# Delta-rule layer with a 4-bit MLP: unpacking, short-convolution scalings, silu and row norms placed in other slots of the hand-written order

## The chip, the cores and the metric

One Trainium2 chip, all 8 of its cores; the kernel is one program on every core. The metric is the device time of the slowest core in microseconds (us). The kernel before takes 962.96 us (median of 3 runs, 962.07 to 963.48). Engines are named as in the profile: PE is TensorE, DVE VectorE, ACT ScalarE, POOL GpSimd, SP SyncE.

## The reference, cut to what matters

Four layers run one after the other: a Mamba mixer with experts, a gated delta rule with a 4-bit MLP as gate, linear attention with experts, and latent attention with experts. The change touches the second alone:

```python
# 8 key heads, 16 value heads of 128 wide, sequence of 512 per batch row
fused_qkv = x @ w_qkv.T
conv_out  = causal depthwise convolution of 4 taps over the sequence
q, k, v   = silu(conv_out) split; q, k = l2_norm(q), l2_norm(k)
ctx, _    = gated_delta_rule(q, k, v, beta, alpha)   # per head, a state of 128x128
s         = silu(x @ w_gate.T) * rms_norm(ctx) * rms_w @ w_out.T
g = silu( (gelu(x @ Wg.T) * (x @ Wu.T)) @ Wd.T )     # Wg, Wu, Wd unpacked from 4 bits
x = x + s * g
```

## The kernel before, in words

`delta_rule_and_mlp` handles the 16 value heads in four **turns** (`gi` 0 to 3, also called groups) of 4 value and 2 key heads. In the trace of core 2 the turns' main parts end near 271, 403, 535 and 661 us, and the stage ends near 692 us. Each engine has one stream of instructions, written out by hand; streams meet only in semaphores, so an instruction that waits holds up everything behind it on its own engine. The sequence is cut into 4 chunks of 128.

A turn has these parts:

- **Start.** ACT does `silu(i)` and `square(i)` on the 4 query and key tiles (L1484, L1488), PE sums the squares over the partitions (`squares`, L1238), ACT takes ln and exp of them (`norms`, L1588 and L1591), DVE multiplies (`norm`, L1985), and PE makes the products of keys with keys and queries (`gram`, L1172). From turn 1 on, PE also runs the four down products of the MLP of the turn before (`mlp_down`, L1262), and DVE adds them up (`sum_down`, L1870, L1873). DVE then builds the matrices (`build_l`, `build_a`).
- **First pair** and **second pair**: the triangular matrices of chunks 0 and 1, then of 2 and 3, are inverted in 7 levels `s` (`inverse`). A level is on PE two transposes and products, a product that waits for DVE's `dr_W` (L1210 waits for L1842), and on DVE a subtraction (L1855). What else a level carries stands in `middle_...` and `beside_...`. The second pair carries the MLP's up products, the recurrence of chunks 0 and 1 (`key_state`, `solve`, `read_and_grow` on PE; `residue`, `grow`, `gate` on DVE; `solved`, `read` on ACT) and the unpacking of the next turn's weights.
- **Tail**: the recurrence of chunks 2 and 3, the row norms of the outputs (`out_norm`: PE, then ACT; `gated` on DVE, L1937), the output products (`out`, L1348) and their sums (`add`, L1944, L1947), and the first steps of the next turn: `decay_rows`, `decays`, `project` (L1146), `tap` (ACT, first tap of the convolution, L1480) and `conv` (DVE, three more taps, L1794).

The 4-bit weights of a turn come in 6 **units**. A unit is `take_unit` on DVE (2 instructions, L234 and L235), `unpack_unit` on ACT (3, L244 to L246) and `finish_unit` on POOL (5, L255 to L265). Two buffers: unit n can be taken, and unpacked, only once POOL is done with unit n-2. `out(c)` on PE waits for `gated(c)` and, to have its bank free, for `add(c-1)`, both on DVE. ACT holds one table of functions at a time; `natural_log_exp_and_others` serves ln and exp, another serves silu.

## Time and profile before

| | before |
|---|---|
| median of 3 runs | 962.96 us |
| the profiled execution | 961.69 us |
| its span on the slowest core, core 2 | 960.0 us |
| spans of the eight cores | 950.4 to 960.0 us |
| mean granted PE clock, the two dies | 0.942 and 0.946 |
| busy: PE, DVE, ACT, POOL | 83%, 67%, 51%, 29% |

The profiled execution is 1.3 us under the median of the runs, and 1.7 us of it lie outside core 2's span. In the rows of a timeline the columns are: start (us from the span's start), duration of the merged group (us), engine, line, operation, written tile and read tiles, form, count, and in brackets the idle time of that engine just before and what ended it. In the rows on waits: who waited, at which line, for whom, total us, times, longest. In windows: the stretch, its length, busy us (count) of PE, PE's weight loads, DVE, ACT and POOL, then the granted clock, the DMA share and GB/s.

### The profile page before, as it was taken

What the parts mean: (1) busy time and instruction counts of PE and PEld (TensorE: products, weight loads), DVE (VectorE), ACT (ScalarE), POOL (GpSimd) and SP (SyncE); (2) the same over time, 40 slices, a digit from 0 to 9 for tenths busy, and PEclk for the clock granted to TensorE, in tenths of its full rate; (3) what the DMA queues carried; (4) which work ended last, traced back from release to release, by engine and by line L of the source; (5) the groups of instructions that cost most, each with busy time, mean ns of one, the idle gap of its engine ahead of it and who ended that gap; (6) DMA issues with size and microseconds to landing.
All of it is one profiled execution on the core that took longest, in us unless ns stands there. A gap on an engine that the chain in (4) does not pass through costs nothing. (4 is left out here: it accounts for less than half of the span.)

```text
span 960.0 us, 12556 instructions; the slowest of 8 cores (950.4 to 960.0 us)
## 1 busy us (share of the span) xinstructions
PE 800.3 (83%) x4083; PEld 596.3 (62%) x4083; DVE 643.4 (67%) x1429; ACT 485.0 (51%) x970; POOL 282.6 (29%) x354
## 2 busy tenths in 40 slices
PE   4699845788888799987898887999665899799998
PEld 1344423557875568755587755798554688766777
DVE  5999986688645877745877558764432566668872
ACT  4765625665456565647564565634221333444552
POOL 0264402469750464810648504600020000000000
PEclk9989987699999999999999999999977799899999
DMA  7000012003000002000030030000067900200000
GB/s 185 24 1 0 1 41 75 1 1 111 23 1 23 1 21 91 23 1 23 0 112 23 1 85 12 2 1 1 1 181 275 295 1 1 96 3 1 1 1 12
DMA packets 17441, 42.00 MB, mean 44 GB/s; under 512 B 7392, under 2 KB 8960, under 8 KB 15328
## 3 DMA queue, kind: packets, MB, share of 16 engines
q1 hardware_dynamic: 15712, 30.86, 10.6%
q0 software_dynamic: 1664, 10.34, 3.3%
q8 instruction: 33, 0.54, 0.2%
q14 instruction: 32, 0.26, 0.1%
HBM read 36.67 MB, written 0.26 MB: 38 GB/s over the span
## 5 line engine op out<-in xcount | busy, mean ns | idle before, releaser
L1794 DVE SCALAR_TENSOR_TENSOR dr_qkv<-bank,dr_cw,dr_qkv 128x511 f32<-128x511 f32 (+2 forms) x96 | 71.2, 747 | 7.8 <-ACT dr_qkv L1480 5.6
L1210 PE MATMUL bank<-dr_W,dr_X 128*128 128x128 f32 x384 | 53.1, 281 | 23.7 <-DVE dr_W L1842 23.7
L1542 ACT ACTIVATE dr_X<-bank 128x256 f32<-128x256 f32 x96 | 35.5, 382 | 71.1 <-PE bank L1196 71.0
L1210 PEld LDWEIGHTS bank<-dr_W,dr_X 128*128 128x128 f32 x384 | 47.9, 191 | 37.2 <-DVE dr_W L1842 33.7
L1146 PE MATMUL bank<-xn_fm,dr_wq 128*128 128x512 f32 x128 | 63.1, 621 | 3.0 <-DVE dr_A L1825 3.0
L1674 POOL TENSOR_SCALAR_AFFINE_SELECT dr_L<-dr_L 128x512 f32<-128x512 f32 x16 | 10.2, 636 | 169.0 <-DVE dr_L L1812 169.0
L544 POOL TENSOR_TENSOR ma_dbx<-ma_u,ma_b_row 128x512 f32<-128x512 f32 x32 | 43.1, 1353 | 53.1 <-DVE ma_h L646 34.7
L1701 POOL COPY dr_Lc<-dr_L 128x256 f32<-128x256 f32 x96 | 53.2, 609 | 8.6 <-PE bank L1200 8.6
L779 PE MATMUL bank<-e_part,e_w 128*128 128x512 f32 (+1 forms) x200 | 54.5, 419 | 0.4 <-DVE shared L945 0.4
L1348 PE MATMUL bank<-dr_wo,dr_o 128*128 128x256 f32 x128 | 33.6, 408 | 16.6 <-DVE dr_o L1937 16.6
L646 DVE TENSOR_TENSOR_SCAN ma_h<-ma_da,ma_dbx 128x512 f32<-128x512 f32 x32 | 45.6, 1424 | 1.5 <-POOL ma_dbx L544 0.4
L363 PE MATMUL bank<-ma_hc,ident 128*128 128x512 f32 x64 | 35.9, 645 | 11.3 <-DVE ma_hc L611 11.3
L779 PEld LDWEIGHTS bank<-e_part,e_w 128*128 128x128 f32 (+1 forms) x200 | 38.6, 202 | 9.2 <-DVE shared L945 1.3
L1842 DVE TENSOR_TENSOR dr_W<-bank,dr_same 128x256 f32<-128x256 f32 x96 | 37.7, 416 | 8.0 <-PE bank L1200 7.2
L1348 PEld LDWEIGHTS bank<-dr_wo,dr_o 128*128 128x128 f32 x128 | 24.5, 199 | 25.1 <-DVE dr_o L1937 20.7
L852 ACT ACTIVATE e_hp<-shared 128x512 fp32r<-128x512 f32 (+1 forms) x25 | 15.8, 633 | 45.8 <-DVE shared L945 45.8
L1146 PEld LDWEIGHTS bank<-xn_fm,dr_wq 128*128 128x128 f32 x128 | 23.5, 198 | 24.2 <-issue 19.8
L2407 POOL MEMSET mla_wv<- 128x512 f32 x1 | 0.5, 526 | 121.3 <-POOLq L49 121.3
L1855 DVE TENSOR_TENSOR dr_Yb<-dr_Ya,bank 128x256 f32<-128x256 f32 x48 | 20.2, 422 | 21.7 <-PE bank L1210 21.2
L1172 PE MATMUL bank<-dr_qkv 128*128 128x128 f32 x128 | 22.0, 334 | 14.5 <-DVE dr_qkv L1985 14.5
L1480 ACT ACTIVATE dr_qkv<-bank,dr_cw 128x512 f32<-128x512 f32 x32 | 22.1, 689 | 23.8 <-PE bank L1146 23.3
L940 DVE TENSOR_TENSOR shared<-shared,bank 128x512 f32<-128x512 f32 (+1 forms) x25 | 17.2, 687 | 23.6 <-PE bank L779 21.8
(392 smaller groups left out, 2268.7 us busy)
## 6 DMA issues: line engine op xcount, KB each, us to landing
e_w<-in_e_w POOLq DMA_DIRECT2D x4, 1328.0 KB, 16.5
dr_wq<-in_dr_wq SPq DMA_DIRECT2D x4, 1024.0 KB, 6.5
e_w<-in_e_w POOLq DMA_DIRECT2D x1, 2560.0 KB, 25.2
e_w<-in_e_w SPq DMA_DIRECT2D x1, 2048.0 KB, 13.3
dr_wg<-in_dr_wg SPq DMA_DIRECT2D x4, 512.0 KB, 8.0
dr_wo<-in_dr_wo SPq DMA_DIRECT2D x4, 512.0 KB, 3.9
mla_wo<-in_mla_wo SPq DMA_DIRECT2D x1, 2048.0 KB, 11.1
mla_wqn<-in_mla_wqn SPq DMA_DIRECT2D x1, 1536.0 KB, 9.4
```

Source lines behind the costliest of these rows:

```text
L363: pe.matmul(y_ps[k][:], ident[:], hc[:, i % 4, :], start=(n == 0), stop=(n == NS - 1)).then_inc(sig["y_used"], 1)
L544: pool.tensor_tensor(dbx[:, i % 4, :], u[:, k, :], b_row[:, n % 3, :], ALU.mult).then_inc(sig["dbx"], 1)
L646: dve.tensor_tensor_scan(h[:, i % 2, :], da[:, i % DA, :], dbx[:, i % 4, :], 0.0, ALU.mult, ALU.add).then_inc(sig["h"], 1)
L779: last = pe.matmul(out, l, r, start=(q == 0), stop=(q == len(terms) - 1))
L1146: last = pe.matmul(ps[TILE[i]][:], wq[:, k, i * P:(i + 1) * P], xn_fm[:, k, :], start=(k == 0), stop=(k == K2 - 1))
L1210: last = pe.matmul(ps[WB[j]][:, HW + q * P:HW + (q + 1) * P], X[:, j, q, :], W[:, j, of_pair(q)], start=True, stop=True)
L1348: last = pe.matmul(out_cols, o[:, c % 2, h, :], wo[:, h, :], start=(h == 0), stop=(h == HG - 1))
L1480: act.activation(qkv[:, i, :], ps[TILE[i]][:], ACT.Copy, scale=cw[:, i, 3:4]).then_inc(sig["tap0"], 1)
L1542: act.activation(X[:, j].rearrange("p q n -> p (q n)"), ps[XB[j]][:, 0:HW], ACT.Copy).then_inc(sig["xt"], 1)
L1701: pool.tensor_copy(Lc[:, j, s - 1, :].rearrange("p (h n b) -> p h n b", h=HG, n=1 << s), L[:, c].rearrange("p h (b two n) -> p h two n b", ...
L1794: ins = dve.scalar_tensor_tensor(out=qkv[:, i, n:], in0=ps[TILE[i]][:, 0:S - n], scalar=cw[:, i, 3 - n:4 - n], in1=qkv[:, i, n:], op0=ALU. ...
L1842: dve.tensor_tensor(blocks(W[:, j]), blocks(ps[WB[j]][:, 0:HW]), bc(same[s - 1][:], 2, 1 << s), ALU.mult).then_inc(sig["w"], 1)
```

## The change

No instruction is added or taken away, save that a table load of ACT falls elsewhere. The same work is put into other slots:

- **Second pair.** DVE took unit `s` in level `s` (0 to 5) and ACT unpacked unit `s-1` in level `s` (1 to 6). Now DVE takes units 0 to 3 in levels 0, 2, 3, 5 and ACT unpacks units 0 to 2 in levels 1, 3, 4. Levels 1 and 4 on DVE carry no unit.
- **Tail, units.** DVE takes unit 4 after `gated(1)` and unit 5 after `gate(2)`. ACT unpacks unit 3 after `out_norm(0)`, unit 4 after `read(2)`, unit 5 after `read(3)`.
- **Tail, order on DVE.** `gated(0)` comes ahead of `decayed_keys(2)`, `gated(1)` ahead of `add(0)`, `grow(2)` and `gate(2)`. The third tap of `conv(1)` comes after `gated(3)`. In the last turn this order holds too, with `sum_down(3, 0)` between `gated(1)` and `add(0)`.
- **Tail, next turn's steps on ACT.** `silu` and `square` of tiles 0 and 1 come around `tap(3)`, so the table for silu is loaded ahead of `tap(3)`.
- **Start.** PE runs `mlp_down(0)`, `squares(0)`, `squares(1)`, `mlp_down(1)`, `squares(2)`, `squares(3)`, `mlp_down(2)`, `mlp_down(3)` in place of the alternation down, squares four times over. On DVE `sum_down` 0 and 1 come first, 2 after `norm(1)`, 3 after `norm(3)`, and `build_l(0)` after that, no longer between `norm(1)` and `norm(2)`.

```diff
--- before.py
+++ after.py
@@ -1385,9 +1385,12 @@
                         decay_rows(0, 1)
                     pe.wait_ge(sig["e_row"], at("e_row", 2))
                     for i in range(QK):
-                        if gi:
-                            mlp_down(gi - 1, i)
+                        if gi and i % 2 == 0:
+                            mlp_down(gi - 1, i // 2)
                         squares(i)
+                    if gi:
+                        mlp_down(gi - 1, 2)
+                        mlp_down(gi - 1, 3)
                     if gi:
                         pe.wait_ge(sig["y"], at("y", 0))
                     decay_rows(gi, 2)
@@ -1479,12 +1482,12 @@
                         act.wait_ge(sig["proj"], at("proj", i + 1))
                         act.activation(qkv[:, i, :], ps[TILE[i]][:], ACT.Copy, scale=cw[:, i, 3:4]).then_inc(sig["tap0"], 1)
 
-                    def silu(i):
+                    def silu(i, at=at):
 
                         act.wait_ge(sig["conv"], at("conv", i + 1))
                         act.activation(qkv[:, i, :], qkv[:, i, :], ACT.Silu).then_inc(sig["silu"], 1)
 
-                    def square(i):
+                    def square(i, at=at):
 
                         act.wait_ge(sig["silu"], at("silu", i + 1))
                         if i >= 2:
@@ -1576,7 +1579,7 @@
                         tap(3)
                         decays(0, 0)
                         decays(0, 1)
-                    for i in range(QK):
+                    for i in range(2 if gi else 0, QK):
                         silu(i)
                         square(i)
                     act.preload_act_table_set("natural_log_exp_and_others")
@@ -1631,19 +1634,23 @@
                         elif s == 6:
                             read(1)
                             gelu(7)
-                        if s >= 1 and gi + 1 < NG:
-                            unpack_unit(act, packed, gi + 1, s - 1)
+                        if s in (1, 3, 4) and gi + 1 < NG:
+                            unpack_unit(act, packed, gi + 1, (1, 3, 4).index(s))
 
                     inverse(0, beside_first)
                     inverse(1, beside_second)
                     more, then = gi + 1 < NG, counts(gi + 1)
                     act.preload_act_table_set("natural_log_exp_and_others")
                     out_norm(0)
+                    if more:
+                        unpack_unit(act, packed, gi + 1, 3)
                     solved(2)
                     out_norm(1)
                     if more:
                         decays(gi + 1, 0)
                     read(2)
+                    if more:
+                        unpack_unit(act, packed, gi + 1, 4)
                     out_norm(2)
                     solved(3)
                     if more:
@@ -1651,12 +1658,17 @@
                         tap(0, then)
                     read(3)
                     if more:
+                        unpack_unit(act, packed, gi + 1, 5)
                         tap(1, then)
                     out_norm(3)
                     if more:
                         decays(gi + 1, 1)
                         tap(2, then)
+                        silu(0, then)
                         tap(3, then)
+                        square(0, then)
+                        silu(1, then)
+                        square(1, then)
                 gates_of_row(act, nv, gate_, lambda t: acc[:, t, :], lambda t: act.wait_ge(nv["acc"], CH * (NG - 1) + t + 1))
 
             @block.gpsimd
@@ -1787,10 +1799,11 @@
                     be = be_all[:, gi, :]
                     dve.memset(state[:], 0.0).then_inc(sig["s"], 1)
 
-                    def conv(i, at=at):
-
-                        dve.wait_ge(sig["tap0"], at("tap0", i + 1))
-                        for n in (1, 2, 3):
+                    def conv(i, at=at, taps=(1, 2, 3)):
+
+                        if taps[0] == 1:
+                            dve.wait_ge(sig["tap0"], at("tap0", i + 1))
+                        for n in taps:
                             ins = dve.scalar_tensor_tensor(out=qkv[:, i, n:], in0=ps[TILE[i]][:, 0:S - n], scalar=cw[:, i, 3 - n:4 - n],
                                                            in1=qkv[:, i, n:], op0=ALU.mult, op1=ALU.add)
                             if n < 3:
@@ -1964,8 +1977,8 @@
                             grow(1)
                             gate(1)
                             hidden(7)
-                        if gi + 1 < NG and s < NU:
-                            take_unit(dve, packed, gi + 1, s)
+                        if gi + 1 < NG and s in (0, 2, 3, 5):
+                            take_unit(dve, packed, gi + 1, (0, 2, 3, 5).index(s))
 
                     if gi == 0:
                         gates()
@@ -1985,15 +1998,17 @@
                         dve.tensor_tensor(qkv[:, i, :], qkv[:, i, :], ps[TILE[i]][:], ALU.mult).then_inc(sig["norm"], 1)
 
                     if gi:
-                        for t in range(CH - 1):
-                            sum_down(gi - 1, t)
+                        sum_down(gi - 1, 0)
+                        sum_down(gi - 1, 1)
                     norm(0)
                     norm(1)
                     if gi:
-                        sum_down(gi - 1, CH - 1)
-                    build_l(0)
+                        sum_down(gi - 1, 2)
                     norm(2)
                     norm(3)
+                    if gi:
+                        sum_down(gi - 1, 3)
+                    build_l(0)
                     build_l(1)
                     build_a(0)
                     build_a(1)
@@ -2001,14 +2016,18 @@
                     inverse(1, beside_second)
                     more, then = gi + 1 < NG, counts(gi + 1)
                     residue(2)
+                    gated(0)
                     decayed_keys(2)
-                    gated(0)
-                    grow(2)
-                    gate(2)
+                    gated(1)
+                    if more:
+                        take_unit(dve, packed, gi + 1, 4)
                     if not more:
                         sum_down(gi, 0)
                     add(0)
-                    gated(1)
+                    grow(2)
+                    gate(2)
+                    if more:
+                        take_unit(dve, packed, gi + 1, 5)
                     residue(3)
                     add(1)
                     if not more:
@@ -2022,10 +2041,12 @@
                     gate(3)
                     add(2)
                     if more:
-                        conv(1, then)
+                        conv(1, then, (1, 2))
                     else:
                         sum_down(gi, 3)
                     gated(3)
+                    if more:
+                        conv(1, then, (3,))
                     add(3)
                     if more:
                         conv(2, then)
```

## Rows read from the trace of the kernel before

**Rows 1.** Waits of PE, 145 to 700 us, core 2: total us, times, longest.

```profile
PE bank L1210 <- DVE dr_W L1842: 23.7, 17, 2.7
PE bank L1348 <- DVE dr_o L1937: 16.6, 11, 2.7
```

**Rows 2.** Waits of PE in the second pairs of turns 0, 1, 2 (core 2).

```profile
PE bank L1210 <- DVE dr_W L1842: 4.8, 3, 2.0
...
PE bank L1210 <- DVE dr_W L1842: 3.6, 3, 1.7
...
PE bank L1210 <- DVE dr_W L1842: 3.8, 3, 1.7
```

**Rows 3.** Timeline of DVE, second pair of turn 2: start, us, line, [idle before].

```profile
505.13 1.48 DVE L235 TENSOR_SCALAR nv_sg<-nv_code 128x512 int32<-128x512 int32 x1
506.54 0.74 DVE L1842 TENSOR_TENSOR dr_W<-bank,dr_same 128x256 f32<-128x256 f32 x2
...
509.20 0.42 DVE L235 TENSOR_SCALAR nv_sg<-nv_code 128x512 int32<-128x512 int32 x1
...
517.63 1.49 DVE L235 TENSOR_SCALAR nv_sg<-nv_code 128x512 int32<-128x512 int32 x1
519.03 0.74 DVE L1842 TENSOR_TENSOR dr_W<-bank,dr_same 128x256 f32<-128x256 f32 x2
```

**Rows 4.** Timeline of PE, second pair of turn 2.

```profile
507.00 1.16 PE L1210 MATMUL bank<-dr_W,dr_X 128*128 128x128 f32 x8 [1.62 <-DVE dr_W L1842]
...
519.50 1.16 PE L1210 MATMUL bank<-dr_W,dr_X 128*128 128x128 f32 x8 [1.65 <-DVE dr_W L1842]
```

**Rows 5.** Timeline of ACT, change from turn 2 to turn 3.

```profile
535.95 0.71 ACT L244 ACTIVATE shared<-nv_m 128x512 f32<-128x512 int32 x1
...
537.82 1.28 ACT L1640 ACT_TABLE_LOAD   x1
539.11 0.66 ACT L1564 ACTIVATE bank<-bank,eps 128x512 f32<-128x512 f32 x1
...
567.08 1.28 ACT L1485 ACT_TABLE_LOAD   x1
568.38 0.63 ACT L1485 ACTIVATE dr_qkv<-dr_qkv 128x512 f32<-128x512 f32 x1
```

**Rows 6.** Timeline of DVE, change from turn 2 to turn 3.

```profile
540.42 0.75 DVE L1937 SCALAR_TENSOR_TENSOR dr_o<-dr_o,dr_rw,bank 128x512 f32<-128x512 f32 x1 [0.66 <-ACT bank L1565]
544.20 1.13 DVE L1922 SCALAR_TENSOR_TENSOR dr_state<-dr_state,dr_gl,bank 128x128 f32<-128x128 f32 x4 [3.03 <-PE bank L1327]
...
546.60 0.74 DVE L1937 SCALAR_TENSOR_TENSOR dr_o<-dr_o,dr_rw,bank 128x512 f32<-128x512 f32 x1
550.29 1.12 DVE L1910 SCALAR_TENSOR_TENSOR dr_R<-bank,dr_nbg,dr_vtok 128x128 f32<-128x128 f32 x4 [2.95 <-PE bank L1298]
...
583.70 0.75 DVE L1808 SCALAR_TENSOR_TENSOR dr_L<-dr_A,bank 128x256 f32<-128x256 f32 x2 [1.32 <-PE bank L1172]
```

**Rows 7.** Timeline of PE, change from turn 2 to turn 3.

```profile
547.40 1.99 PE L1348 MATMUL bank<-dr_wo,dr_o 128*128 128x256 f32 x8 [2.40 <-DVE dr_o L1937]
...
552.07 1.11 PE L1318 MATMUL bank<-dr_R,dr_Y 128*128 128x128 f32 x8
...
569.72 1.12 PE L1238 MATMUL bank<-dr_sq,ones 128*128 128x512 f32 x2 [1.66 <-ACT dr_sq L1492]
...
582.44 3.64 PE L1172 MATMUL bank<-dr_qkv 128*128 128x128 f32 x20 [3.03 <-DVE dr_qkv L1985]
```

**Rows 8.** Timeline of PE, same out step: turns 0 to 1, then last turn.

```profile
282.85 3.49 PE L1348 MATMUL bank<-dr_wo,dr_o 128*128 128x256 f32 x8 [2.40 <-DVE dr_o L1937]
...
673.82 1.99 PE L1348 MATMUL bank<-dr_wo,dr_o 128*128 128x256 f32 x8 [2.73 <-DVE dr_o L1937]
```

**Rows 9.** Windows of core 2: busy (x), granted clock, DMA.

```profile
284.00:286.00 2.00, 2.00 (x6) 1.64 (x5) 0.00 (x0) 0.00 (x0) 0.00 (x0) 0.50 0.00 0
...
625.00:669.00 44.00, 43.51 (x302) 40.20 (x301) 24.38 (x62) 17.86 (x42) 0.00 (x0) 1.00 0.00 1
```

## The prediction, made before the change was run

> **What bounds the kernel now.** I read the waits of PE between 145 and 700 us first. PE is the engine most nearly full there (83% of the span, the table above), and most of its idle time stands in few places: 23.7 us in the product L1210 that waits for DVE's `dr_W`, 16.6 us in the output product that waits for `gated` [rows 1]. So a gain has to come out of PE's waits, and the work itself is unchanged. Then I read the timelines of DVE, ACT and PE side by side, in the second pair and over the change from turn 2 to 3. The three changes of turns repeat within 0.1 us up to the output product, so one is shown.
>
> In the second pairs of turns 0, 1 and 2, PE waits 4.8, 3.6 and 3.8 us, three times each [rows 2]. What ends each wait is `dr_W`, and what stands right before `dr_W` on DVE is a unit: L235 at 505.13 takes 1.48 us, and `dr_W` starts at 506.54, PE at 507.00 after 1.62 us of waiting; the same at 517.63, 519.03 and 519.50 [rows 3, 4]. The same instruction took 0.42 us at 509.20 [rows 3]. Between turns PE waits 2.40 us at 547.40 for `gated(1)`, 1.66 us at 569.72 for ACT's squares and 3.03 us at 582.44 for `norm(3)` [rows 7]; the output product before and the one after these two add 1.8 us together (the three waits of that line are 4.2 us in each change).
>
> **The change, part by part.** Times of turn 2 stand for all three.
>
> *Second pair.* Level 1 loses its unit (two instructions, up to 1.5 us each), so `dr_W` of level 2 starts about 2.7 us sooner than 506.54 and PE's 1.62 us go. Level 4's unit goes too; level 3 gets one instead, ahead of the `dr_W` of 519.03. That unit no longer waits for POOL: POOL is at that time idle, since ACT unpacks the unit before only behind `read(0)`. I take 0.8 us for it (2 x 0.42), starting at 516.1 when `gate(0)` is done; `dr_W` is then ready at 517.5, just when PE is done with the MLP's up product at 517.7. So 1.65 us go, and the 0.5 us of level 5 with them, for level 4 has no unit. Level 5's unit may fall under POOL's work: 0.8 to 3.0 us from 527.9 on, against a PE that needs `dr_W` at 531.0, gives a new wait of 0 to 0.5 us; I take 0.1. ACT's unpacking in levels 3 and 4 stands where it stood. In turn 0, 0.93 of the 4.8 us is level 1, which waits for a DMA of codes and stays. The sum is 3.8 + 3.5 + 3.7 = **11.0 us** (bounds 9 to 11.3).
>
> *Tail, in the old trace's times, as if the second pair had gained nothing.* ACT's last unpacking starts at 535.95 and ends when the table load starts, 537.82 [rows 5]: 1.87 us. Without it `out_norm(0)` starts at 537.2 instead of 539.11, and `gated(0)`, now ahead of `decayed_keys(2)`, at 538.6 instead of 540.42 [rows 5, 6]. PE's wait of 1.0 us at the first output product goes. ACT then unpacks unit 3 until 540.4, so `solved(2)` and `out_norm(1)` stay where they were, and `gated(1)` can start at 542.1 instead of 546.60, where it stood behind `grow(2)` (544.20) [rows 6]. But `out(1)` also waits for `add(0)`, and between `gated(1)` (0.75) and `add(0)` (0.4) DVE now takes unit 4, under POOL's work on unit 3: 0.8 to 3.0 us [rows 3]. PE is ready at 543.7; `add(0)` is done between 544.1 and 546.3. I take 1.9 us for the unit, as it meets POOL halfway: `out(1)` at 545.1, 2.3 us sooner than 547.40 [rows 7]. Next, `grow(2)` (1.12), `gate(2)` (0.7), unit 5 (0.8 to 3.0) and `residue(3)` (1.12) stand in line on DVE [rows 6]. With 2.8 us for the unit, `solve(3)` goes at 550.8 instead of 552.07 [rows 7]: of the 2.3 us, 1.0 is given back. Bounds: 548.6 to 552.0. Behind it, unpacking unit 5 on ACT makes `tap(1)` 0.7 us later, which nothing waits for, and `gated(3)` comes 0.7 us sooner as it passes a tap: `out(3)` and `project(3)` come 2.0 us sooner.
>
> *Start.* `project(3)` ended at 566.2, now 564.2. The table load (1.28, 567.08) comes ahead of `tap(3)`, so `silu(0)`, at 568.38 before, starts near 563.8 [rows 5] and `square(0)` is done at 565.6, while PE is still in `mlp_down(0)`: the wait of 1.66 us goes. `square(3)` is done near 569.0 instead of 574.2; with two down products behind the squares, PE has work to 574.9, where before it ran dry. ACT's table load, lns and exps (6.1 us) end near 575.1 and `norm(3)` at 575.7 instead of 582.38, so `gram` starts 6.7 us sooner than 582.44 and waits 0.3 us instead of 3.03. `build_l(0)` (1.6) and one `sum_down` (0.35) now stand between `norm(3)` and `build_l(1)`, which goes at 577.6 instead of 583.70 [rows 6]: **6.1 us** for each change, tail and start together, 18.3 us for three (bounds 12 to 22). From `build_l(1)` on DVE's chain is the old one.
>
> *Clock.* After the 2.40 us wait at turn 0 to 1, the output product takes 3.49 us instead of 1.99, at a granted clock of 0.50, which is 1.2 GHz [rows 7 to 9]. Turn 1 to 2 shows the same loss; from `out_norm(0)` to `build_l(1)` both changes take 1.7 us more than the third. The new wait there is 1.4 us. I count both back: **3.4 us** (bounds 0 and 3.4; a new fall elsewhere is not excluded).
>
> *Last turn.* No units. `gated(1)` can go at 667.8, so `out(1)`, which waited 2.73 us at 673.82, starts when PE is ready, at 671.0 [rows 8]: **2.8 us**. Behind it everything keeps its distances.
>
> Sum: 11.0 + 18.3 + 3.4 + 2.8 = 35.5 us. The stage after issues its weights' DMAs behind the delta stage, so it moves as a whole. The profiled execution becomes 961.7 - 35.5 = 926.2; against the median, 1.3 us higher, **927.5 us**.
>
> What the 1.5 us of L235 are: beside POOL's two-input instructions it takes 1.49, in their gaps 0.42 [rows 3]. The Trainium skill (SBUF, State Buffer, "Who interferes with whom") calls it an exclusive lock of a port pair, held for a whole instruction, for DVE's tensor_scalar and for operations with two SBUF inputs. The trace agrees. By that rule alone, with POOL at work all the time, each unit in the tail would be held twice and cost 3.0 us, which would make the sum 31.6 us instead of 35.5.
>
> **The rivals.**
>
> *A. The tail gives its gain back.* Both units in the tail meet POOL fully, or wait for POOL to finish unit 3: `out(1)` at 546.3, `solve(3)` at 552 or later, the wait in front of `out(1)` stays near 2.4 us and with it the slow clock. For it: in the second pair DVE waited for POOL up to 1.6 us ahead of a unit, and POOL's unit of 6.3 us now starts later. Against it: POOL is done with unit 3 about 1 us ahead of need. Then each change gives 4 us instead of 6.1 and the clock nothing: a gain of 11 + 12 + 2.8 = 26 us, 937 us; with level 5's wait and one more, 941.
>
> *B. Slower: the clock.* Many short waits in place of few long ones keep PE at half clock over the changes of turns. The place is from `out(1)` to `gram`, some 31 us of PE work each; three times that at half clock costs 93 us, less the 35 gained: 1,020 us. It decides against the change from some 35 us of work at half clock. Against it: the clock fell after the longest waits only, and stood at 1.00 where PE is busy 43.5 of 44 us [rows 9].
>
> *C. Nothing.* The named waits are ended by something not shown and fill up again: 961 to 965 us. The order of start times in three engines speaks against it.
>
> *D. More.* Units fall into POOL's gaps in the tail too: `solve(3)` at 548.6 gives 2 us more per change, 921 us.
>
> **How the numbers follow.** Forecast (gains of 28 to 39 us) 0.70, A 0.18, D 0.06, B 0.03, C 0.03. Forecast alone covers 924 to 935; with half of A and some of D the range is 922 to 938. A difference of 0.2% (1.9 us) is what a measurement can tell from none: faster 0.94, same 0.03, slower 0.03.
>
> **What would show it.** In the new profile: L1210 waits no more in second pairs than 1 us for turn 0 and 0.5 for the others; `out(1)` waits 0.1 to 2.5 us in the changes, `solve(3)` up to 1; L1238 waits under 0.3, `gram` under 0.6; no stretch at 0.50 after `out(1)`; the last turn's `out(1)` doesn't wait. I am wrong if DVE waits for POOL ahead of units 4 or 5, if a table load appears twice around `silu`, or if L1172 or `build_l(1)` waits for a new engine.

## The result, and the profile after

The changed kernel takes 919.07 us (median of 4 runs, 917.92 to 920.54); the kernel before, timed on the same chip, 963.22 us (median of 4). The ratio is 0.953, 95% interval 0.948 to 0.958. The forecast, 927.5 us with a range of 922 to 938, had the sign and most of the mechanisms, but the time is 8.4 us under it and 3 us outside the range. The profiled execution took 920.15 us, where the forecast for it was 926.2. On some of the chips of the later experiments both kernels took longer (the kernel before up to 983 us in the median), with a lower granted clock on some of the cores.

First the page of the changed kernel: the span, and part 1.

```profile
span 918.4 us, 12556 instructions; the slowest of 8 cores (908.8 to 918.4 us)
...
PE 793.4 (86%) x4083; PEld 593.1 (65%) x4083; DVE 639.8 (70%) x1429; ACT 485.2 (53%) x970; POOL 282.0 (31%) x354
```

The engines do the same work (PE was busy 800 us and is 793), in 42 us less. Next the waits of PE in the delta stage, core 2, to be held against [rows 1]:

```profile
PE bank L1210 <- DVE dr_W L1855: 13.7, 11, 2.7
...
PE bank L1172 <- DVE dr_qkv L1998: 4.2, 3, 2.7
PE bank L1348 <- DVE s_mix L1960: 3.1, 2, 1.5
PE bank L1348 <- DVE dr_o L1950: 2.6, 4, 1.2
PE bank L1172 <- DVE dr_L L1825: 2.5, 3, 0.9
...
PE bank L1348 <- DVE s_mix L1957: 1.5, 1, 1.5
```

L1210's waits fell from 23.7 to 13.7 us, `out`'s behind `gated` from 16.6 to 2.6 us, with 4.6 us of a new kind (3.1 and 1.5): `out(1)` now waits for `add(0)` (`s_mix`), once in each change of turns. Of the 13.7 us left in L1210, 10.7 are in the first pairs and 3.0 in level 1 of the second pairs, of which more below. Where the time went is best read by stretches. I cut the stage at starts on PE's timeline: first projection, first transposes of L (L1186) of each pair, first `out_norm` (L1338) behind each second pair, and the layer's end (L145), on every core. Means over the eight cores, us:

| stretch | before | changed | gain | forecast |
|---|---|---|---|---|
| turn 0, start and first pair | 75.61 | 73.77 | 1.84 | 0 |
| second pairs of turns 0, 1, 2 | 133.90 | 119.91 | 13.99 | 11.0 |
| three changes of turns, each with the first pair behind it | 262.80 | 240.33 | 22.47 | 18.3 + 3.4 |
| second pair of turn 3 | 39.38 | 39.38 | 0 | 0 |
| last tail | 38.73 | 35.17 | 3.56 | 2.8 |
| the stage | 550.4 | 508.5 | 41.9 | 35.5 |

So of the 6.4 us that the forecast lacks in the stage, 3.0 are in the second pairs, 1.8 in turn 0, 0.8 in the changes of turns, 0.8 in the last tail. The stage gives 41.9 us; the two profiled executions differ by 41.5 us, the two medians by 44.2.

**Second pairs.** PE's timeline in the second pair of turn 2, core 2: the up product (L1250) and, behind it, L1210 of levels 2, 4 and 6.

```profile
474.71 1.03 PE L1250 MATMUL bank<-xn_fm,nv_wup 128*128 128x256 f32 x4
475.58 1.05 PE L1210 MATMUL bank<-dr_W,dr_X 128*128 128x128 f32 x8
...
485.29 1.03 PE L1250 MATMUL bank<-xn_fm,nv_wup 128*128 128x256 f32 x4
486.16 1.05 PE L1210 MATMUL bank<-dr_W,dr_X 128*128 128x128 f32 x8
...
495.84 1.03 PE L1250 MATMUL bank<-xn_fm,nv_wup 128*128 128x256 f32 x4
496.71 1.12 PE L1210 MATMUL bank<-dr_W,dr_X 128*128 128x128 f32 x8
```

L1210 starts 0.87 us after the up product, with nothing in brackets: no wait. The same two steps in the kernel before, the up product that precedes the row of 519.50 in [rows 4], and what follows that row:

```profile
516.82 1.03 PE L1250 MATMUL bank<-xn_fm,nv_wup 128*128 128x256 f32 x4
...
520.50 1.03 PE L1298 MATMUL bank<-dr_state,dr_qkv 128*128 128x256 f32 x4
```

From 516.82 to 519.50 are 2.68 us, 1.81 more than 0.87, where the bracket of 519.50 says 1.65; and L1210 then holds PE 1.00 us (to 520.50) instead of 0.89. A bracket of 1.65 us cost 1.92 us. That is the mis-sized term: three waits of 3.8 us shown in a pair cost 4.6 us. Undisturbed pairs (no half clock in them, no wait for codes) went from 44.05 to 39.45.

Not all pairs of the changed kernel are undisturbed. On cores 2, 3, 5 and 6, ten of the twelve second pairs of turns 0 to 2 take 40.20 to 41.08 us, since DVE waits for the DMA of the next turn's codes ahead of unit 0, and L1210 of level 1 behind it. DVE and PE, core 2, turn 0:

```profile
227.17 0.43 DVE L234 TENSOR_SCALAR nv_m<-nv_code 128x512 int32<-128x512 int32 x1 [2.08 <-DMA shared<-in_nv_gate_s]
```

```profile
228.32 1.16 PE L1210 MATMUL bank<-dr_W,dr_X 128*128 128x128 f32 x8 [1.19 <-DVE dr_W L1855]
```

The prediction knew this wait for turn 0 alone (0.93 us); on core 2 it is now 1.19, 1.22 and 0.60 us in turns 0, 1 and 2. In the mean it takes back 0.5 us per pair, 1.6 us in all, so that the waits that went were worth more than the 14.0 us of the table.

**Change from turn 2 to 3.** PE of the changed kernel, core 2 (out(0), out(1), solve(3), squares of tiles 0 and 1, first and last `gram` products):

```profile
505.77 1.95 PE L1348 MATMUL bank<-dr_wo,dr_o 128*128 128x256 f32 x8
...
511.05 1.97 PE L1348 MATMUL bank<-dr_wo,dr_o 128*128 128x256 f32 x8 [1.55 <-DVE s_mix L1960]
...
515.69 1.11 PE L1318 MATMUL bank<-dr_R,dr_Y 128*128 128x128 f32 x8
...
531.19 2.26 PE L1238 MATMUL bank<-dr_sq,ones 128*128 128x512 f32 x4
...
540.87 1.56 PE L1172 MATMUL bank<-dr_qkv 128*128 128x128 f32 x12
543.37 1.60 PE L1172 MATMUL bank<-dr_qkv 128*128 128x128 f32 x12 [0.93 <-DVE dr_L L1825]
```

and DVE over the tail (`gated(0)`, `gated(1)`, unit 4, `add(0)`, second half of unit 5, `residue(3)`):

```profile
504.38 0.75 DVE L1950 SCALAR_TENSOR_TENSOR dr_o<-dr_o,dr_rw,bank 128x512 f32<-128x512 f32 x1 [0.15 <-ACT bank L1568]
...
507.79 0.75 DVE L1950 SCALAR_TENSOR_TENSOR dr_o<-dr_o,dr_rw,bank 128x512 f32<-128x512 f32 x1 [2.06 <-ACT bank L1568]
508.45 0.71 DVE L234 TENSOR_SCALAR nv_m<-nv_code 128x512 int32<-128x512 int32 x1
509.08 1.49 DVE L235 TENSOR_SCALAR nv_sg<-nv_code 128x512 int32<-128x512 int32 x1
510.49 0.41 DVE L1960 TENSOR_TENSOR s_mix<-s_mix,bank 128x256 f32<-128x256 f32 x1
...
512.79 1.49 DVE L235 TENSOR_SCALAR nv_sg<-nv_code 128x512 int32<-128x512 int32 x1
514.20 1.11 DVE L1923 SCALAR_TENSOR_TENSOR dr_R<-bank,dr_nbg,dr_vtok 128x128 f32<-128x128 f32 x4
```

out(0) doesn't wait. out(1) waits 1.55 us, for `add(0)` at 510.49, which stands behind unit 4: 0.71 and 1.49 us. `solve(3)` at 515.69 is 14.5 us behind the first `out_norm` (501.18), against 16.6 before. The squares wait no more (1.66 before), and `gram` waits 0.93 us at 543.37 for `dr_L`, where it waited 3.03 for the norms [rows 7]. On the cores at full clock it waits twice, 0.42 us for the norms and 0.75 us for `dr_L`, more than the 0.3 us of the forecast and the 0.6 us of its signs.

### The profile page after: what moved, and what is told of

It reads as the page before. It is cut to its first block and busy times, and to the rows that moved or that the text cites. A ratio compares the mean times of both kernels' runs of the same rounds, so it can differ in the third digit from the quotient of the medians.

```text
span 918.4 us, 12556 instructions; the slowest of 8 cores (908.8 to 918.4 us)
## 1 busy us (share of the span) xinstructions
PE 793.4 (86%) x4083; PEld 593.1 (65%) x4083; DVE 639.8 (70%) x1429; ACT 485.2 (53%) x970; POOL 282.0 (31%) x354
## 5 line engine op out<-in xcount | busy, mean ns | idle before, releaser
L1210 PEld LDWEIGHTS bank<-dr_W,dr_X 128*128 128x128 f32 x384 | 49.1, 194 | 24.5 <-DVE dr_W L1855 20.6
L1210 PE MATMUL bank<-dr_W,dr_X 128*128 128x128 f32 x384 | 52.7, 281 | 13.7 <-DVE dr_W L1855 13.7
L363 PE MATMUL bank<-ma_hc,ident 128*128 128x512 f32 x64 | 36.2, 651 | 11.3 <-DVE ma_hc L611 11.3
L1348 PE MATMUL bank<-dr_wo,dr_o 128*128 128x256 f32 x128 | 31.1, 385 | 7.3 <-DVE s_mix L1960 3.1
L814 PE MATMUL bank<-e_w,e_hp 128*128 128x256 f32 (+1 forms) x200 | 32.2, 306 | 1.0 <-DVE e_hp L920 1.0
L1250 PE MATMUL bank<-xn_fm,nv_wgt 128*128 128x256 f32 x128 | 32.9, 380 | 0.0
L1250 PE MATMUL bank<-xn_fm,nv_wup 128*128 128x256 f32 x128 | 32.8, 379 | 0.0
```

Of the source, the lines that this page charges most:

```text
L363: pe.matmul(y_ps[k][:], ident[:], hc[:, i % 4, :], start=(n == 0), stop=(n == NS - 1)).then_inc(sig["y_used"], 1)
L814: last = pe.matmul(ps[bank][:, (t % 2) * D:(t % 2 + 1) * D], part_, w2[0:rows(u), u, :], start=((u == 0 or not packed) and t % 2 == 0 and ...
L1210: last = pe.matmul(ps[WB[j]][:, HW + q * P:HW + (q + 1) * P], X[:, j, q, :], W[:, j, of_pair(q)], start=True, stop=True)
L1250: last = pe.matmul(ps[MLP][:, n * HS:(n + 1) * HS], w_[:, gi % 2, k, f * P:(f + 1) * P], xn_fm[:, k, z_ * HS:(z_ + 1) * HS], start=(k == 0 ...
```

## The experiments

Shown below for each is its edit, what was expected, and what came out. "Before" and "changed" are the two kernels. Times compare only with those beside them from the same chip; where those are wide, the lengths of the stage's stretches on all eight cores carry the verdict. A change of turns has two lengths below: from the first `out_norm` behind the second pair to the next turn's first L1186, or, where the text says "with its first pair", to the end of the first pair behind it.

**e1: the units alone.**

```diff
-if gi + 1 < NG and s < NU:   take_unit(dve, packed, gi + 1, s)
+if gi + 1 < NG and s in (0, 2, 3, 5):   take_unit(..., (0, 2, 3, 5).index(s))
-if s >= 1 and gi + 1 < NG:   unpack_unit(act, packed, gi + 1, s - 1)
+if s in (1, 3, 4) and gi + 1 < NG:   unpack_unit(..., (1, 3, 4).index(s))
+# ACT: units 3, 4, 5 behind out_norm(0), read(2), read(3)
+# DVE: unit 4 behind gated(1), unit 5 behind residue(3)
```

> The kernel before with only the places of the 4-bit units changed (levels 0, 2, 3, 5 on DVE and 1, 3, 4 on ACT, units 3 to 5 unpacked in the tail; unit 4 taken after gated(1), unit 5 after residue(3), since DVE's old order of the tail is kept). Theory of the prediction: the waits of L1210 in the second pairs of turns 0 to 2 go, 11 us in all, and the tail gives nothing, as gated(1) still stands behind grow(2): about 952 us. Rival, that the prediction left out slow clock behind the waits inside the second pairs: 13 to 15 us, 948 to 950 us, with the second pair of turn 0 losing more than 4.8 us of length. Rival that the units in the tail cost what they gave in the pair: 960 us or more.

945.12 us against 962.42 on the same chip, ratio 0.985 (0.978 to 0.991): 17 us less. The three second pairs are 13.8 us shorter and the changes of turns with their first pairs 2.4 us. The first rival's size is right, but half clock explains only a part: the pairs of turns 1 and 2 lost 4.2 and 4.5 us as well, on cores that showed no slow clock there. It is the cost of a wait beyond its bracket, as above.

**e2: DVE's order in the tail alone.**

```diff
 residue(2)
-decayed_keys(2)
-gated(0)
-grow(2)
-gate(2)
-add(0)
-gated(1)
+gated(0)
+decayed_keys(2)
+gated(1)
+add(0)
+grow(2)
+gate(2)
 residue(3)
+# third tap of conv(1) behind gated(3)
```

> The kernel before with only DVE's order in the tail changed (gated(0) ahead of decayed_keys(2), gated(1) ahead of add(0), grow(2) and gate(2), the third tap of conv(1) behind gated(3)); no unit is moved. Theory of the prediction: out(1) starts about 2.4 us sooner in three changes of turns and 2.8 us sooner in the last turn, gated(3) 0.5 us sooner, 11.5 us; with the half-clock stretch after out(1) gone in those changes that show it, 3.4 us more: 948 us. Rival, that the clock falls all the same at the next wait (the one for norm(3)): 951.5 us.

946.15 us, ratio 0.984 (0.982 to 0.986): 16.3 us less; the stage is 15.6 us shorter. The last tail is 35.17 us on every core, against 38.16 to 39.85. In the changes of turns the wait of 3.03 us for the norms was still there and the clock fell behind it on some cores, but that cost little (see e9 and the point on the clock).

**e3: the start alone.**

```diff
-for i in range(QK):
-    if gi: mlp_down(gi - 1, i)
-    squares(i)
+# PE: down 0, squares 0, 1, down 1, squares 2, 3, down 2, down 3
-norm(0); norm(1); sum_down(3); build_l(0); norm(2); norm(3)
+norm(0); norm(1); sum_down(2); norm(2); norm(3); sum_down(3); build_l(0)
+# ACT: silu(0) ahead of tap(3), square(0), silu(1), square(1) behind it
```

> The kernel before with only the start of a turn changed (order of mlp_down and squares on PE, of sum_down and build_l on DVE, silu and square of two tiles before and after tap(3) on ACT). Theory of the prediction: the waits of 1.66 and 3.03 us in front of L1238 and L1172 go but for 0.3 us, 4.2 us for each of three changes, and turn 0 is unchanged: 12.6 us, 950.5 us. Rival: turn 0 profits too, since DVE no longer builds L(0) between the norms there either, 1.5 to 2.5 us more (948 to 949 us), seen as a shorter time from the first projection to the first transposes of L.

947.99 us, ratio 0.985 (0.983 to 0.987): 14.4 us less. Changes of turns with their first pairs: 3.8, 4.4 and 4.6 us less. Turn 0's start with its first pair: 73.59 us against 75.61, so the rival stands.

The three gains add up to 48 us, the change gives 44. The times alone are too coarse for that difference (the interval of e1 is 12 us wide), but the stage says the same: 16.3, 15.6 and 14.8 us make 46.6, the change gives 41.9. So the units cost something in the new tail that they don't cost in the old one. e5 shows it.

**e4: turn 0 alone undone.**

```diff
 # changed kernel, DVE, turn 0 only
 norm(1)
+build_l(0)
 norm(2)
 norm(3)
-build_l(0)
```

> The changed kernel with build_l(0) put back between norm(1) and norm(2) in turn 0 alone. The prediction counted nothing for turn 0: 919 us, as the changed kernel. Rival: turn 0's start is 1.5 to 2.5 us longer again, 920.5 to 921.5 us.

921.75 us, 40.7 us under the kernel before on that chip, where the changed kernel was 44.2 us under it on its own. PE's `gram` of turn 0 on core 0, in e4:

```profile
176.57 4.64 PE L1172 MATMUL bank<-dr_qkv 128*128 128x128 f32 x20 [3.03 <-DVE dr_qkv L1998]
```

and in the changed kernel:

```profile
174.40 4.04 PE L1172 MATMUL bank<-dr_qkv 128*128 128x128 f32 x20 [1.61 <-DVE dr_qkv L1998]
```

The wait for the norms is 3.03 us with `build_l(0)` between them and 1.61 us without. Turn 0's start and first pair are 74.64 us in e4 and 73.77 in the changed kernel (means; 73.9 to 76.3 and 73.2 to 74.4). Of this 0.9 us, 1.3 are lost up to L1186 and 0.5 come back in the first pair (37.83 us against 38.30). So the rival holds in its cause, but the length is under its 1.5 to 2.5 us. The kernel before has 75.61; the other 1.0 us of the 1.8 in the table is not isolated. Turn 0's start, up to L1186, runs at a mean granted clock of 0.68 and 0.69 on core 2 of the two kernels, with long stretches at 0.50, and the same stretch of the changed kernel was 74.41 and 73.62 us long in two later runs (e12, e15). The prediction left this edit out.

**e5, e6, e10, e13, e14: the units of the tail elsewhere.** e5 and e14 are one kernel, e6, e10 and e13 the other.

```diff
 # changed kernel, DVE         e5, e14         e6, e10, e13
 decayed_keys(2)
+# unit 4                      here
 gated(1)
-take_unit(4)
 add(0)
 grow(2)
 gate(2)
-take_unit(5)
+# unit 4                                      here
 residue(3)
+# unit 5                      here            here
```

> The changed kernel with DVE taking unit 4 ahead of gated(1), in the 2.0 us in which it waits for ACT there, and unit 5 behind residue(3). Theory, that the units in the tail hold up add(0) and residue(3) through POOL: out(1) starts 1.5 us and solve(3) about 1.6 us sooner in each change of turns, and the time is 4 to 5 us less than the changed kernel's, 914 to 915 us. Rival, that DVE's waits there are hidden or that ACT and POOL, which get unit 5 later, take over: 918 to 920 us.

> The changed kernel with DVE taking unit 4 behind gate(2) and unit 5 behind residue(3). Theory: add(0) comes straight behind gated(1), so out(1) starts 1.5 us sooner, but unit 4 stands where unit 5 stood; residue(3) starts when its data are there or up to 1 us later: 3 to 4.5 us less than the changed kernel in all, 915 to 916 us. Rival, that unit 4 in front of residue(3) costs as before: no gain, 919 us.

Both shorten each change of turns (to L1186) from 43.4 us (43.8 at most) to 41.66 us, on every core: 5.3 us in all. For e6 that is more than the 3 to 4.5 us expected. DVE in e5, core 2 (unit 4, `gated(1)`, `add(0)`):

```profile
498.39 0.42 DVE L234 TENSOR_SCALAR nv_m<-nv_code 128x512 int32<-128x512 int32 x1
498.73 0.42 DVE L235 TENSOR_SCALAR nv_sg<-nv_code 128x512 int32<-128x512 int32 x1
500.53 0.75 DVE L1950 SCALAR_TENSOR_TENSOR dr_o<-dr_o,dr_rw,bank 128x512 f32<-128x512 f32 x1 [1.38 <-ACT bank L1568]
501.19 0.42 DVE L1960 TENSOR_TENSOR s_mix<-s_mix,bank 128x256 f32<-128x256 f32 x1
```

and PE (out(1), solve(3)):

```profile
502.08 1.89 PE L1348 MATMUL bank<-dr_wo,dr_o 128*128 128x256 f32 x8
...
506.64 1.11 PE L1318 MATMUL bank<-dr_R,dr_Y 128*128 128x128 f32 x8
```

Unit 4 takes 0.42 + 0.42 us where DVE had nothing to do and POOL hadn't begun with unit 3. out(1) doesn't wait (it waited 1.55), and `solve(3)` comes 4.56 us behind it, with nothing in brackets. The times, 938.7 and 933.2 us beside 983.4 for the kernel before on that chip, have no run of the changed kernel beside them and give no finer size.

> The changed kernel with unit 4 taken behind gate(2) and unit 5 behind residue(3), once more. From the stage lengths seen before: 1.8 us less in each of three changes than the changed kernel beside it, 5 us in all, 914 us where that one has 919. Rival, that the later units lengthen something behind the stage: less than 3 us.

927.9 us beside 932.4 us for the changed kernel. The difference of 4.5 us is of the size expected, but with four runs from 926.7 to 958.0 us it is a weak one; the changes of turns, 41.66 us again, say more.

> The changed kernel with unit 4 taken behind gate(2) and unit 5 behind residue(3). The stage lengths seen so far say 1.78 us less per change of turns than the changed kernel, so 5.3 us less time in all: about 914 where the changed kernel has 919. Rival: part of it is given back behind the stage, 2 us or less are left in the time.

> The changed kernel with unit 4 taken ahead of gated(1) and unit 5 behind residue(3). Both orders showed the same length between turns (41.66 us): the same time as the run with unit 4 behind gate(2), within 1 us.

e14: 927.17 us (6 runs, 924.43 to 928.08), ratio 0.947 (0.942 to 0.953), beside 931.96 us (7 runs, 928.05 to 943.66) for the changed kernel, ratio 0.952 (0.945 to 0.958): 4.8 us less, and the slowest run of e14 is as long as the fastest of the changed kernel. e13's runs went from 913.3 to 1016.6 us, ratio 0.940 (0.926 to 0.954), too wide for a size; its changes of turns are 41.66 us again.

**e7: silu back behind tap(3).**

```diff
-for i in range(2 if gi else 0, QK):
+for i in range(QK):
     silu(i); square(i)
 ...
 tap(2, then)
-silu(0, then)
 tap(3, then)
-square(0, then); silu(1, then); square(1, then)
```

> The changed kernel with silu and square of tiles 0 and 1 back behind tap(3). Theory of the prediction: ACT's row from tap(3) over silu, squares, ln and exp to norm(3) is what ends last ahead of gram, so each of three changes is longer by the table load and a silu less the time in which ACT waited for tap(3), about 2 us: 925 us. Rival, that the two down products moved behind the squares were the cause alone: 919 to 920 us.

Each change with its first pair is 82.28 us in the mean instead of 80.11: 2.2 us longer, as expected (82.15 to 82.25 in 22 of 24 cases; 83.36 in two on core 2, where half clock followed the wait of 1.65 us). The squares wait again (PE, core 6):

```profile
532.19 2.31 PE L1238 MATMUL bank<-dr_sq,ones 128*128 128x512 f32 x4 [1.66 <-ACT dr_sq L1495]
```

The time, 938.9 us, is of the same chip as the first of e5 and e6 (before: 983.4) and says nothing finer.

**e8: the old alternation of down products and squares.**

```diff
-for i in range(QK):
-    if gi and i % 2 == 0: mlp_down(gi - 1, i // 2)
-    squares(i)
-if gi: mlp_down(gi - 1, 2); mlp_down(gi - 1, 3)
+for i in range(QK):
+    if gi: mlp_down(gi - 1, i)
+    squares(i)
```

> The changed kernel with PE's old alternation of mlp_down and squares. Theory: the sum of squares of the last tile comes two down products later (3.5 us), of which ACT has about 2 us to spare, so ln and exp end 1 to 2 us later in each of three changes: 922 to 925 us. Rival, that ACT alone sets norm(3): 919 to 920 us.

1.5 us longer for each change (81.58 against 80.09), as expected; `gram` waits 1.96 us for the norms (core 6), 0.42 in the changed kernel on such cores:

```profile
541.76 1.16 PE L1172 MATMUL bank<-dr_qkv 128*128 128x128 f32 x8 [1.96 <-DVE dr_qkv L1995]
```

Its time, from that chip too, is 943.6 us, with runs from 936.0 to 1031.3 us, and gives no size.

**e9: the old order of gated, and unit 5 behind residue(3).**

```diff
 # changed kernel, DVE
-gated(0); decayed_keys(2); gated(1); take 4; add(0); grow(2); gate(2); take 5; residue(3)
+decayed_keys(2); gated(0); grow(2); gate(2); add(0); gated(1); take 4; residue(3); take 5
```

> The changed kernel with DVE's old order of the tail for decayed_keys, gated, grow, gate and add (unit 4 behind gated(1), unit 5 behind residue(3)); everything else of the change stays. Theory: the wait in front of out(1) is back at some 2.4 us, and with it, on those cores and turns where the granted clock falls to 0.50, about 1.7 us more; so each change is 2 to 3 us longer and differs between cores, the last turn is 3 us longer, and the time is 930 to 932 us. Rival, that the clock falls only where the wait in front of gram stands too: no core shows 0.50 behind out(1), 928 us.

The changes of turns (to L1186) are 44.48 us in 7 of 24 cases (three on each of eight cores) and 46.0 to 46.2 in the other 17, where the changed kernel has 43.43 to 43.78 in all of them. PE on cores 0 and 4, the same product behind the same wait:

```profile
268.23 3.35 PE L1348 MATMUL bank<-dr_wo,dr_o 128*128 128x256 f32 x8 [2.56 <-DVE dr_o L1950]
```

```profile
270.43 1.99 PE L1348 MATMUL bank<-dr_wo,dr_o 128*128 128x256 f32 x8 [2.56 <-DVE dr_o L1950]
```

Full clock or half behind the same 2.56 us: the clock's fall costs 1.68 us of length. At full clock e9 is 1.04 us longer than the changed kernel, which waits 1.55 us at the same place and has unit 5 ahead of `residue(3)`, and 2.8 us longer than e10, where `out(1)` doesn't wait and unit 5 stands as in e9. The last tail is 38.17 to 41.17 us instead of 35.17. Over the stage e9 is 10.7 us longer than the changed kernel. Time 942.5 us beside 932.4: ratio to before 0.963 (0.956 to 0.971) against 0.955 (0.948 to 0.962).

**e11: the first unit one level later.**

```diff
 # e10, second pair
-take_unit in levels (0, 2, 3, 5), unpack_unit in (1, 3, 4)
+take_unit in levels (1, 2, 3, 5), unpack_unit in (2, 3, 4)
```

> As the run with unit 4 behind gate(2) and unit 5 behind residue(3), and besides the first unit taken in level 1 and unpacked in level 2 instead of 0 and 1. Theory: the DMA of codes that DVE waits for ahead of dr_W in level 1 of turn 0 is hidden, up to 1.5 us less, 0 to 0.3 us in turns 1 and 2: 0.5 to 1.5 us less in all. Rival: the unit in level 1 delays dr_W of level 2 again by up to 1 us per turn: 1 to 3 us more.

The rival, and more than its 1 to 3 us: every second pair of turns 0 to 2 is 41.3 us long, on all cores, where the others are 39.45 to some 41, 1.4 us more than e10's in the mean. The DMA of codes no longer shows, but the unit taken in level 3 now waits for POOL and is held by it, and with it `dr_W` and L1210 of level 4 (not level 2, as the rival said):

```profile
244.34 1.16 PE L1210 MATMUL bank<-dr_W,dr_X 128*128 128x128 f32 x8 [1.64 <-DVE dr_W L1855]
```

```profile
241.84 0.70 DVE L234 TENSOR_SCALAR nv_m<-nv_code 128x512 int32<-128x512 int32 x1 [0.83 <-POOL nv_wgt L265]
242.46 1.49 DVE L235 TENSOR_SCALAR nv_sg<-nv_code 128x512 int32<-128x512 int32 x1
```

A bracket of 1.64 us stands for 1.8 us of length here (41.27 less 39.45). The time, 942.2 us, has runs from 928.8 to 1021.5 us and gives no size.

**e12, e15: the changed kernel again.**

> The changed kernel itself, beside the three others on one chip. 918 to 920 us.

> The changed kernel itself, beside the two: 919 us by the first measurement. If the stage is 42 us shorter than before and nothing else differs, the ratio to before is 0.956; if something outside the stage gains too, 0.953 or less.

932.4 and 932.0 us, with the kernel before at 974.8 and 983.1 us. Ratios 0.955 (0.948 to 0.962) and 0.952 (0.945 to 0.958). Both intervals hold 0.956, what the stage alone gives, as well as 0.953. Whether the 2 us by which the medians differ more than the stage are real stays open.

## Why the prediction was wrong, point by point

Two steps failed: the waits inside the second pairs were priced by the idle time in brackets (3.0 us too little), and turn 0 was put at nothing though `build_l(0)` moves there too (1.8 us). The rest are smaller terms.

- **What bounds the kernel: right.** PE's work stayed the same and the gain came out of its waits at the places named.
- **Second pairs: mechanism right, size 3 us short.** Levels 2, 4 and 5 lost their waits, the unit in level 3 didn't delay `dr_W`, and the one in level 5 cost PE nothing. The failing term is "1.62 us go, 1.65 us go, and 0.5": the brackets were taken as the cost. By start to start they cost 1.9, 1.9 and 0.8 us. With turn 0, where the wait of 2.04 us also brought half clock (L1210 and `solve(0)` behind it took 1.31 and 1.92 us), the pairs gave 14.0 us, not 11.0. That clock loss in turn 0 was in the trace and was not read; it is in four of eight cores, and its worth (1.8 us in the mean, with the kernel before's own waits for codes) and the new waits for codes (1.6 us) about cancel. So nearly all of the 3.0 us is the price of the brackets: 3 x 4.6 = 13.8 us against 11.3 of brackets taken as lost.
- **Tail: mechanism right, sizes near.** out(1) was to start 2.3 us sooner and did so by 2.1 (9.87 us behind `out_norm(0)` instead of 11.93), its wait was put at 1.4 and is 1.55; `solve(3)`, put 1.3 us sooner, is 2.1 sooner. Unit 4 took 2.0 us (1.9 taken), unit 5 was held in its second half only: 1.8 us, not 2.8. With both, the tail up to `out(3)` gave 2.4 us, not 2.0.
- **Start of turns 1 to 3: mechanism right, a size that partly offsets the tail's.** e7 and e8 confirm both halves of it, 2.2 and 1.5 us. `gram` still waits 1.2 us, not 0.3, so the start gave 3.9 us, not 4.1. At full clock a change with its first pair went from 86.44 (core 4, turn 0 to 1) to 80.09: 6.35 us against the 6.1 of the forecast.
- **Start of turn 0: this step failed.** The prediction treated the reordering of `build_l(0)` as something of the later turns. In turn 0 it stood between the norms as well. The stretch gained 1.8 us; e4 puts back 1.4 us of wait and 0.9 us of length, and what the other 1.0 us are is open.
- **Clock: right.** One fall costs 1.7 us, as taken. It fell behind out(1) in 15 of 24 changes, as on core 2 in two of three: 1.2 us per change in the mean, where 1.1 was taken. That one core's three changes gave the share of all 24 is luck. Half clock behind the wait for the norms is a second fall that I rightly gave no price. On core 4 and core 0 of the kernel before:

```profile
277.85 1.99 PE L1348 MATMUL bank<-dr_wo,dr_o 128*128 128x256 f32 x8 [2.40 <-DVE dr_o L1937]
...
312.89 2.50 PE L1172 MATMUL bank<-dr_qkv 128*128 128x128 f32 x20 [3.03 <-DVE dr_qkv L1985]
```

```profile
276.88 3.57 PE L1348 MATMUL bank<-dr_wo,dr_o 128*128 128x256 f32 x8 [2.40 <-DVE dr_o L1937]
...
313.49 3.99 PE L1172 MATMUL bank<-dr_qkv 128*128 128x128 f32 x20 [3.03 <-DVE dr_qkv L1985]
```

The stretch to L1186 is 52.31 us on core 0 and 49.29 on core 4, but the first pair behind it 35.99 against 37.15: of the 3.0 us, 1.2 come back at once, and what stays, 1.9, is about the 1.7 us of the first fall. The change from turn 2 to 3 on core 2 has the second fall alone (`gram` of 3.64 us [rows 7]) and takes 50.40 + 36.07 = 86.47 us, as long as core 4's with none, 49.29 + 37.15 = 86.44. In both the first wait in the pair is one of 1.4 us for DVE; that DVE's row `build_l`, `build_a` sets the pace there is the reading, not tested by itself.

- **Last tail: mechanism right, size from core 2.** 3.0 us on cores at full clock, 3.6 in the mean, since the clock fell behind the wait of 2.73 us on three of eight cores (39.57 to 39.85 us against 38.16 to 38.17), not on core 2. The 2.8 us again were 0.2 short.
- **From the profile to the median:** 1.3 us were added, as the kernel before's profiled execution was that much under its median. The changed kernel's was 1.1 us over its own. That is 2.4 of the 8.4 us; the other 6.0 lie between the forecast profile, 926.2 us, and the measured one, 920.15.
- **The range** failed because its lower end let only the terms with an unknown cost vary (the units beside POOL). The terms taken from brackets had no bound, and a missed edit has none by nature.
- **The rivals.** A (tail gives back its gain) didn't come, though its cause is real in part: units 4 and 5 where they stand cost 1.8 us per change, which e5 and e6 recover. How much of that is POOL's doing no run isolates, as both orders also take the units out of the way; the rows of unit 4 (2.0 us for 0.8) put it at some 1.2 us, an estimate. B and C didn't show; no half clock is left between `out(1)` and `gram`. D's number, 921 us, is the nearest to the measured 919, but by luck: `solve(3)` came 2.1 us sooner and not 3.5, and the changes of turns gave 0.8 us more than forecast, not 6. D's mechanism, units in POOL's gaps, is what e5 builds by hand.
- **The signs.** Two didn't come true: L1210 still waits in second pairs by more than 1 us in turn 0 and 0.5 us in the others on core 2 (the codes), and `gram` by more than 0.6 us (`dr_L`).

What DVE's take costs beside POOL: unit 4 took 0.71 and 1.49 us beside POOL's products, and 0.42 and 0.42 us in e5 before POOL begins. POOL in the changed kernel and in e5, core 2:

```profile
507.60 1.27 POOL L260 TENSOR_TENSOR nv_wup<-nv_wup,shared 128x512 f32<-128x512 f32 x1
508.83 1.45 POOL L261 TENSOR_TENSOR shared<-shared 128x512 f32<-128x512 f32 x1
```

```profile
499.00 1.27 POOL L258 TENSOR_TENSOR nv_wup<-nv_wup,shared 128x512 f32<-128x512 f32 x1 [8.29 <-ACT shared L246]
```

L235 of 509.08 starts just behind L261 of 508.83 and ends at 510.57, just after L261 does (510.28). By the rule of the Trainium skill (SBUF, State Buffer, "Who interferes with whom"), an exclusive lock of the shared ports, held for a whole instruction by the engine that came first, the trace agrees.

## What to carry to other kernels

Price a wait by the difference of start times against the same step without the wait, not by the idle time that the profile puts in brackets, and read it on more than one core, since the half-clock stretches behind waits differ from core to core. Go through the reordered lists once for each turn of the loop, the first one too, and ask of every line whether it moved there. When a helper operation contends with another engine, put it where its own engine idles and the other hasn't begun.

## What the runs showed of the hardware that was not expected

- The same wait of 2.56 us is followed by half clock (3.35 us for the output product) on one core and by full clock (1.99 us) on another, in one execution; the clock fell in 17 of 24 cases in e9 and in none in the changed kernel, whose longest wait there is 1.55 us. In e7 it fell behind a wait of 1.65 us in 2 of 24 cases. So waits of 1.65, 2.40 and 2.56 us were each seen with the fall and without it.
- On cores 2 and 3 of the changed kernel the granted clock was below full speed for some 4 us with PE busy all the time, in the changes from turn 1 to 2 and from 2 to 3; those changes (to L1186) took 43.47 to 43.78 us instead of 43.44. The window of core 2 behind `out(3)`:

```profile
531.00:535.00 4.00, 4.00 (x13) 2.43 (x12) 2.52 (x5) 3.89 (x7) 0.00 (x0) 0.82 0.96 333
```

- A wait costs PE 0.2 to 0.3 us more than its bracket: the starts of L1210 move by 0.16 us more than the bracket, and the product behind a wait holds PE 0.1 us longer.
